# The last 512 tokens of a graph layer in front of a mixture of experts, in pieces of 384 and 128 instead of 256 and 256

## The chip, the cores and the metric

One core of a Trainium2 chip runs the whole program. The metric is the device time of one execution in microseconds. All arrays are fp32.

## The reference

Two residual layers over 4096 tokens of 128 features. The first normalises the tokens, sends them through a linear map and multiplies by a full 4096 x 4096 adjacency matrix. The second routes each token to the best 2 of 64 experts, each a two-layer network with 256 hidden units, and adds their outputs weighted by a softmax over the two logits.

```
h   = layernorm(x) @ W.T + b
x   = x + adj @ h                                  # adj is 4096 x 4096
xf  = layernorm(x)
top, idx = top_k(xf @ Wr + br, 2); gates = softmax(top)
out = sum over the 2 chosen e of gate_e * (relu(xf @ W1[e] + b1[e]) @ W2[e] + b2[e])
x   = x + out
```

## The kernel before

**The product.** The normalised tokens stand in z_sb as 32 tiles of 128 tokens, already in the form of TensorE's weights. The adjacency is worked through in chunks of 512 of its rows, the tokens that come out: 7 whole chunks (0 to 6), and then the last 512 tokens as two tail pieces of 256 (chunks 7 and 8 of the program). For each chunk TensorE runs over the 32 tiles of z_sb and accumulates into one PSUM bank, acc[0] and acc[1] in turn. An fp32 product of one tile shows as two records in the trace, so a chunk or a piece is 64 records: at line 694 with 512 columns streaming, at line 777 with 256. The adjacency lies in adj_sb, 8 slots of 1 MB. SyncE refills a slot as soon as TensorE has used it (the count adj_used). The tail pieces come as 8 further loads of 1 MB (line 262) into the slots that chunk 6 gives up.

**The route.** Each finished chunk of the product goes through a chain between ScalarE, TensorE and VectorE. ScalarE copies the bank to SBUF (357). `back` on TensorE applies the weight matrix (711). VectorE adds the residual (501), takes statistics and normalises (516). `turn_rows` transposes (717), ScalarE copies (361), `route` makes the logits (723). VectorE adds the bias (520), finds the best two (526, 531), makes one-hot rows (538) and their sum (541). `count_ranks` counts on TensorE (731), and a long run of small VectorE instructions (553 to 613) turns the counts into row numbers, slot_of (589), and into the list of which expert each block of 128 rows belongs to. GpSimd then scatters the rows to DRAM, two indirect DMAs for each tile (325). All this is the function `route_chunk` on VectorE. VectorE runs one `route_chunk` after another, in order, since each takes the counts that the one before left.

**What sets the order.** TensorE's program places the four pieces of work for the chunk before at fixed places within the product of the next chunk. In `tail_chunk(c, tiles_before, places)` these are the tile numbers t after which `back`, `turn_rows`, `route` and `count_ranks` are issued: (2, 11, 13, 21) in the first tail piece, where they serve chunk 6 with 4 tiles, and (2, 13, 15, 21) in the second, where they serve chunk 7 with 2 tiles. The pieces of work for chunk 8 come behind the whole product. At t = EXPERTS_AT = 9 of the second tail piece TensorE also issues `turn_experts` (759): it waits until VectorE has ended the route of chunk 6, and turns the list of experts into a row. VectorE waits for that row and copies it (628) before it starts `route_chunk` for chunk 7 (loop at 629), and with the copy SyncE may start to load expert weights (297, 292). The weights of the first turn of 32 blocks lie partly in adj_sb, so SyncE also waits until the first tail piece's product is done (299).

**Behind the routes.** When chunk 8 is routed, `turn_experts` is done again, VectorE copies the rest of the row (632), and TensorE and VectorE add the second layer's bias for the first four chunks (`bias_pair`, 745 and 737; `add_bias`, 622). `bias_pair(0)` comes on TensorE right behind `count_ranks` of chunk 8, and `bias_pair(1)` behind the second `turn_experts`. VectorE then starts on the expert loop with a copy of a transposed block (644). ScalarE loads the rows for the expert loop (385) when all scatters have landed. The expert loop is 128 blocks of a transpose (805) and two layers (812, 822) on TensorE. From the time that block 68 is written, GpSimd gathers the two outputs of each token with 64 indirect DMAs (335), one behind the other, and VectorE sums them (676). The last stores end the program.

Of the kernel before, what the change touches and what calls it, by code (L numbers as in the profile page):

```python
# [17 lines left out]
P = 128  # L18
N = 4096
D = 128  # L20
# [7 lines left out]
CHUNK = TPC * P  # L28
WHOLE = TILES // TPC - 1
TAIL = TPC // 2  # L30
CHUNKS = WHOLE + 2
SLOTS = 8
CPS = TILES // SLOTS
# [33 lines left out]
assert BLOCKS == 128 and BLOCKS % TURN == 0 and TURNS == LATE  # L67


def gnn_moe(nc, x, adj_t, adj_tail, w_t, w_last, b, w_router, b_router, w_experts, b2, consts, out):  # L70
    F32, BF16 = mybir.dt.float32, mybir.dt.bfloat16
    I32, U32 = mybir.dt.int32, mybir.dt.uint32
    ALU, ACT, AX = mybir.AluOpType, mybir.ActivationFunctionType, mybir.AxisListType
# [4 lines left out]
    with ExitStack() as ctx:  # L78
# [106 lines left out]
            return home[:, at * WCOLS + a:at * WCOLS + b]  # L185


        tail_sb = adj_sb[:, :, :, :].rearrange("p s c n -> p s (c n)").rearrange("p s (c n) -> p s c n", n=TAIL * P)

        acc = [ps(f"acc{i}") for i in range(2)]  # L190
        bank = [ps(f"bank{i}") for i in range(6)]
# [32 lines left out]
        def _(sp):  # L224
# [30 lines left out]
                load_chunk(j, j - 1)  # L255
            with sp.Fori(4, WHOLE) as j:
                load_chunk(j, None)
            for c in range(2):
                for h in range(SLOTS // 2):
                    s = c * SLOTS // 2 + h  # L260
                    sp.wait_ge(adj_used, (WHOLE - 1) * SLOTS + s + 1)
                    sp.dma_start(tail_sb[:, s, :, :], adj_tail[c, :, h * 2 * CPS:(h + 1) * 2 * CPS, :]).then_inc(adj_in[s], 16)


            ov = out.rearrange("(t p) d -> p t d", p=P)
            yv = y_dram.ap().rearrange("(l p u) c -> l p u c", u=QUAD, p=P)
# [46 lines left out]
        @block.gpsimd  # L313
        def _(pool):
            pool.memset(b2_sb[:, :, :], 0.0).then_inc(b2_zeroed, 1)
            pool.memset(zeros[:, :], 0.0).then_inc(zeros_set, 1)

            pool.wait_ge(rows_zeroed, 16 * 8)
            for j in range(CHUNKS):
                pool.wait_ge(slots_ready, j + 1)  # L320
                pool.wait_ge(rows_copied, j + 1)
                first, tiles = (j * TPC, TPC) if j < WHOLE else (WHOLE * TPC + (j - WHOLE) * TAIL, TAIL)
                for t in range(first, first + tiles):
                    for k in range(K):
                        pool.indirect_dma_start(  # L325
                            out=rows_dram[:, :], out_offset=bass.IndirectOffsetOnAxis(ap=slot_of[:, k, t:t + 1], axis=0),
                            in_=rows_sb[:, t, :], in_offset=None).then_inc(dispatched, 16)


            for t in range(TILES):  # L330
                written = -(-DONE_AT[t] // QUAD)
                for s in range(QUADS):
                    pool.wait_ge(y_out[s], 16 * (written // QUADS + (s < written % QUADS)))
                for k in range(K):
                    pool.indirect_dma_start(  # L335
                        out=pairs_sb[:, k, t, :], out_offset=None, in_=y_dram[0:written * QUAD * P, :],
                        in_offset=bass.IndirectOffsetOnAxis(ap=slot_of[:, k, t:t + 1], axis=0)).then_inc(pairs_in[t], 16)

        @block.scalar
        def _(act):  # L340

            def root(g):
                gs = slice(g * GROUP, (g + 1) * GROUP)
                act.wait_ge(h_var, g + 1)
                act.activation(h_sd[:, gs], h_mv[:, gs, 1], ACT.Sqrt, bias=eps[:, 0:1]).then_inc(h_sqrt, 1)

            act.wait_ge(small_ready, 1)
            act.activation(early_root[:, :], eps[:, :], ACT.Sqrt)
            for g in range(TILES // GROUP):
                root(g)  # L350


            def chunk(j, par, first, tiles):

                used = SLOTS * (j + 1) if tiles == TPC else SLOTS * WHOLE + SLOTS // 2 * (j - WHOLE + 1)
                act.wait_ge(adj_used, used)
                act.copy(agg_t[:, 0:tiles * P], acc[par][:, 0:tiles * P]).then_inc(agg_copied, 1)  # L357
                act.wait_ge(var_ready, j + 1)
                act.activation(sd[:, 0:tiles], mv[:, 0:tiles, 1], ACT.Sqrt, bias=eps[:, 0:1]).then_inc(sd_ready, 1)
                act.wait_ge(xlnt_done, j + 1)  # L360
                act.copy(xln_t[:, 0:tiles * P], xlnt_ps[:, 0:tiles * P]).then_inc(xlnt_copied, 1)
                act.copy(rows_sb[:, bass.ds(first, tiles), :], xln[:, 0:tiles, :]).then_inc(rows_copied, 1)
                act.wait_ge(gap_ready, j + 1)
                act.activation(ex[:, 0:tiles], gap[:, 0:tiles], ACT.Exp).then_inc(ex_ready, 1)

            with act.Fori(0, (WHOLE - 1) // 2) as jj:
                for par in range(2):
                    chunk(2 * jj + par, par, TPC * (2 * jj + par), TPC)
            chunk(WHOLE - 1, (WHOLE - 1) % 2, TPC * (WHOLE - 1), TPC)
            for c in range(2):  # L370
                chunk(WHOLE + c, (WHOLE + c) % 2, TPC * WHOLE + TAIL * c, TAIL)


            for p in range(PAIRS):
                act.wait_ge(combt_done, p + 1)
                if p >= 1:
                    act.wait_ge(bias_done, p)
                act.copy(combine_t[:, :], combt_ps[:, :]).then_inc(combt_copied, 1)


            rows_v = rows_dram.ap().rearrange("(l p u) c -> l p u c", u=QUAD, p=P)
            AHEAD = QUADS - 1

            def load_rows(load, slot):
                act.dma_start(xb[:, slot, :, :], rows_v[bass.ds(load, 1), :, :, :].rearrange(
                    "o p u c -> p (o u) c")).then_inc(xb_in[slot], 16)

            def relu_turn(i, last):
                for m in range(TURN):
                    n = TURN * i + m  # L390

                    q = m // QUAD
                    if m % QUAD == 3 and (not last or q + AHEAD < RINGS * QUADS):
                        load = RINGS * QUADS * i + q + AHEAD
                        if not isinstance(load, int) or load >= QUADS:
                            act.wait_ge(xbt_done, QUAD * (load - QUADS + 1))
                        load_rows(load, (q + AHEAD) % QUADS)
                    act.wait_ge(wb_in[m], 16 * (i + 1))
                    act.wait_ge(hid_done, n + 1)
                    if not isinstance(n, int) or n >= 2:  # L400
                        act.wait_ge(y_done, n - 1)
                    for f in range(HID // P):
                        last_f = act.activation(  # L403
                            hid_t[:, m % 2, f, :], bank[2 + m % 2][:, f * P:(f + 1) * P], ACT.Relu,
                            bias=weights(m, WCOLS - HID // P + f, WCOLS - HID // P + f + 1))
                    last_f.then_inc(hid_ready, 1)
                    if m == BIAS_AT[2]:
                        act.wait_ge(combt_done, PAIRS + i + 1)
                        act.wait_ge(bias_done, PAIRS + i)
                        act.copy(combine_t[:, 0:CHUNK // 2], combt_ps[:, 0:CHUNK // 2]).then_inc(combt_copied, 1)  # L410

            act.wait_ge(dispatched, 16 * K * TILES)
            for load in range(AHEAD):
                load_rows(load, load)
            relu_turn(0, False)
            with act.Fori(1, TURNS - 1) as i:
                relu_turn(i, False)
            relu_turn(TURNS - 1, True)

        @block.vector  # L420
        def _(dve):
# [205 lines left out]
            dve.wait_ge(experts_turned, 1)  # L627
            dve.tensor_copy(expert_row[0:1, 0:TURN], expert_ps[0:1, 0:TURN]).then_inc(experts_known, 1)
            for c in range(2):
                route_chunk(WHOLE + c, TPC * WHOLE + TAIL * c, TAIL)  # L630
            dve.wait_ge(experts_turned, 2)
            dve.tensor_copy(expert_row[0:1, TURN:BLOCKS], expert_ps[0:1, TURN:BLOCKS]).then_inc(experts_known, 1)
            for c in range(2 * PAIRS):
# [55 lines left out]
        def _(pe):  # L689
# [81 lines left out]
            def tail_chunk(c, tiles_before, places):  # L771
                j = WHOLE + c
                for t in range(TILES):
                    s = c * SLOTS // 2 + t // (2 * CPS)
                    if t % (2 * CPS) == 0:
                        pe.wait_ge(adj_in[s], 16 * (WHOLE + 1))
                    last = pe.matmul(acc[j % 2][:, 0:TAIL * P], z_sb[:, t, :], tail_sb[:, s, t % (2 * CPS), :],  # L777
                                     start=(t == 0), stop=(t == TILES - 1))
                    if t % (2 * CPS) == 2 * CPS - 1:
                        last.then_inc(adj_used, 1)  # L780
                    if t in places:
                        (back, turn_rows, route, count_ranks)[places.index(t)](j - 1, tiles_before)
                    if c == 1 and t == EXPERTS_AT:
                        turn_experts(WHOLE)
# [3 lines left out]
            with pe.Fori(0, (WHOLE - 1) // 2) as jj:  # L788
                chunk(2 * jj + 1, 1)
                chunk(2 * jj + 2, 0)  # L790
            tail_chunk(0, TPC, (2, 11, 13, 21))
            tail_chunk(1, TAIL, (2, 13, 15, 21))
            for piece in (back, turn_rows, route, count_ranks):
                piece(CHUNKS - 1, TAIL)
            bias_pair(0)
            turn_experts(CHUNKS)
            bias_pair(1)
# [96 lines left out]
```

## Time and profile before

| | us |
|---|---|
| median of 3 runs | 445.03 (443.68 to 447.48) |
| the profiled execution | 445.74 |
| its span, first to last instruction | 443.9 |
| outside the span | 1.84 |

The span falls into four stages: the product of the whole chunks until 217.8 us, the tail until the second layer's first block at 276.9 us, the expert loop until about 414 us, and the gathers with the last sums until the end. All times in rows are microseconds from the start of the span, unless a column says ns. A row of the chain of waits gives the work that ended last, followed back from the end of the program: its start, its duration, engine, tile and line, and the number of instructions that follow each other. PE is TensorE, DVE VectorE, ACT ScalarE, POOL GpSimd, SP SyncE. PEclk is the granted clock of TensorE, 1.00 for 2.4 GHz and 0.50 for 1.2 GHz.

### The profile page before, as it was taken

The numbers are of one execution on the slowest core, as the hardware profiler recorded it, in microseconds if no ns is written. First come the engines' busy times: TensorE is split into PE (matmuls) and PEld (weight loads), VectorE is DVE, ScalarE is ACT, GpSimd is POOL, SyncE is SP. The second block draws the span as 40 slices with busy tenths as digits, with TensorE's granted clock in tenths as the row PEclk, the third lists the DMA queues.
The fourth block names the chain that finished last, engine by engine and source line by source line (L and its number), as shares of the span: only waits on it lengthen the run. The fifth ranks groups of instructions, "written<-read, shape, count | busy, mean of one in ns | idle before, by whom it ended". The sixth has DMA issues, their size and how long they took to land.

```text
span 443.9 us, 7672 instructions
## 1 busy us (share of the span) xinstructions
PE 392.4 (88%) x2048; PEld 271.9 (61%) x2048; DVE 238.5 (54%) x1110; ACT 131.7 (30%) x338; POOL 125.7 (28%) x134
## 2 busy tenths in 40 slices
PE   3999999999999999999999755999999999999200
PEld 1444544545545444454687633999999999999200
DVE  5862364373472663633867865454554554786422
ACT  1011201312012112011122220556656656656100
POOL 2000000006742060150335313000000057777773
PEclk9999999999999999999999956899999999999755
DMA  8999999999998788897812992599999999976432
GB/s 317 402 395 425 429 425 426 427 427 425 425 375 310 278 317 289 283 325 285 288 50 61 390 379 96 179 346 367 365 391 390 384 386 386 400 237 194 123 96 60
DMA packets 51500, 139.30 MB, mean 314 GB/s; under 512 B 6929, under 2 KB 15634, under 8 KB 42258
## 3 DMA queue, kind: packets, MB, share of 16 engines
q1 hardware_dynamic: 42770, 122.21, 72.9%
q0 software_dynamic: 4096, 8.40, 6.1%
q10 hardware_dynamic: 4608, 8.39, 5.2%
q8 instruction: 11, 0.18, 0.2%
q14 instruction: 15, 0.12, 0.1%
HBM read 115.90 MB, written 23.07 MB: 313 GB/s over the span
## 4 chain that ended last, share of the span: by engine, by line
PE 80%; DVE 9%; POOL 4%; issue 3%; DMA 2%; POOLq 0%; ACT 0%; SPq 0%; DVEq 0%
PE acc L694 37%; PE bank L812 12%; PE bank L822 12%; PE acc L702 7%; POOL adj_sb L335 4%; PE bank L805 3%; PE acc L777 3%; PE bank L723 2%; PE bank L711 2%; DMA adj_sb<-adj_t 1%; PE acc L737 1%; PE bank L717 1%; DVE x_sb L622 1%; PE bank L731 1%; DVE x_sb L676 1%
## 5 line engine op out<-in xcount | busy, mean ns | idle before, releaser
L694 PE MATMUL acc<-adj_sb,z_sb 128*128 128x512 f32 x384 | 169.7, 594 | 0.0
L325 POOL DMA_INDIRECT dispatched_rows<-rows_sb,slot_of x64 | 62.9, 983 | 206.5 <-DMA dispatched_rows<-zeros 98.5
L694 PEld LDWEIGHTS acc<-adj_sb,z_sb 128*128 128x128 f32 x384 | 71.1, 190 | 80.4 <-issue 80.4
L335 POOL DMA_INDIRECT adj_sb<-expert_rows,slot_of x64 | 60.5, 946 | 105.6 <-DMA expert_rows<-z_sb 89.8
L666 DVE COPY z_sb<-bank 128x128 f32<-128x128 f32 x128 | 37.2, 291 | 54.7 <-PE bank L822 54.6
L403 ACT ACTIVATE hid_t<-bank,adj_sb 128x128 f32<-128x128 f32 x120 | 37.6, 364 | 23.7 <-PE bank L812 23.4
L644 DVE COPY xb_t<-bank 128x128 f32<-128x128 f32 x128 | 36.0, 282 | 4.3 <-PE bank L805 3.7
L822 PE MATMUL bank<-adj_sb,hid_t 128*128 128x128 f32 x240 | 37.0, 276 | 0.0
L812 PE MATMUL bank<-xb_t,adj_sb 128*128 128x128 f32 x240 | 36.8, 276 | 0.1
L805 PE MATMUL bank<-cst,xb 128*128 128x128 f32 x128 | 35.2, 277 | 1.0 <-DMA xb<-dispatched_rows 1.0
L403 ACT ACTIVATE hid_t<-bank,wb 128x128 f32<-128x128 f32 x88 | 27.6, 364 | 28.1 <-PE bank L812 27.7
L702 PE MATMUL acc<-adj_sb,z_sb 128*128 128x512 f32 x64 | 29.4, 623 | 7.3 <-DMA adj_sb<-adj_t 7.3
L676 DVE SCALAR_TENSOR_TENSOR x_sb<-adj_sb,gates,x_sb 128x128 f32<-128x128 f32 x64 | 22.4, 350 | 18.7 <-DMA adj_sb<-expert_rows,slot_of 17.6
L812 PEld LDWEIGHTS bank<-xb_t,adj_sb 128*128 128x128 f32 x240 | 31.5, 191 | 0.7 <-issue 0.6
L520 DVE TENSOR_TENSOR logits<-bank,br_bc 128x256 f32<-128x256 f32 (+1 forms) x9 | 3.6, 395 | 52.5 <-PE bank L723 52.5
L822 PEld LDWEIGHTS bank<-adj_sb,hid_t 128*128 128x128 f32 x240 | 31.5, 191 | 0.0
L357 ACT COPY agg_t<-acc 128x512 f32<-128x512 f32 (+1 forms) x9 | 4.8, 539 | 87.1 <-PE acc L694 68.6
L777 PE MATMUL acc<-adj_sb,z_sb 128*128 128x256 f32 x128 | 29.6, 382 | 0.0
L812 PE MATMUL bank<-xb_t,wb 128*128 128x128 f32 x176 | 28.0, 283 | 0.3 <-DVE xb_t L644 0.3
L822 PE MATMUL bank<-wb,hid_t 128*128 128x128 f32 x176 | 27.7, 281 | 0.0
L702 PEld LDWEIGHTS acc<-adj_sb,z_sb 128*128 128x128 f32 x64 | 12.7, 201 | 23.2 <-issue 14.2
L777 PEld LDWEIGHTS acc<-adj_sb,z_sb 128*128 128x128 f32 x128 | 23.6, 190 | 3.5 <-issue 0.7
(123 smaller groups left out, 444.1 us busy)
## 6 DMA issues: line engine op xcount, KB each, us to landing
adj_sb<-adj_t SPq DMA_DIRECT2D x56, 1024.0 KB, 12.0
adj_sb<-w_experts SPq DMA_DIRECT2D x60, 257.0 KB, 5.5
wb<-w_experts SPq DMA_DIRECT2D x44, 257.0 KB, 5.2
dispatched_rows<-zeros SPq DMA_DIRECT2D x8, 1024.0 KB, 20.3
adj_sb<-adj_tail SPq DMA_DIRECT2D x8, 1024.0 KB, 4.8
xb<-dispatched_rows ACTq DMA_DIRECT2D x32, 256.0 KB, 5.7
expert_rows<-z_sb SPq DMA_DIRECT2D x32, 256.0 KB, 5.5
zeros<-w_experts SPq DMA_DIRECT2D x12, 257.0 KB, 6.4
```

Of the source, the lines that this page charges most:

```text
L325: pool.indirect_dma_start(out=rows_dram[:, :], out_offset=bass.IndirectOffsetOnAxis(ap=slot_of[:, k, t:t + 1], axis=0), in_=rows_sb[:, t, ...
L335: pool.indirect_dma_start(out=pairs_sb[:, k, t, :], out_offset=None, in_=y_dram[0:written * QUAD * P, :], in_offset=bass.IndirectOffsetOnA ...
L403: last_f = act.activation(hid_t[:, m % 2, f, :], bank[2 + m % 2][:, f * P:(f + 1) * P], ACT.Relu, bias=weights(m, WCOLS - HID // P + f, WC ...
L644: dve.tensor_copy(xb_t[:, m % 2, :], bank[m % 2][:, 0:P]).then_inc(xbt_copied, 1)
L666: dve.tensor_copy(y_sb[:, y, :], bank[4 + m % 2][:, 0:D]).then_inc(y_ready, 1)
L676: dve.scalar_tensor_tensor(x_sb[:, t, :], pairs_sb[:, k, t, :], gates[:, k, t:t + 1], x_sb[:, t, :], ALU.mult, ALU.add).then_inc(f_step, 1)
L694: last = pe.matmul(bank_acc[:, :], z_sb[:, c, :], adj_sb[:, s, i, :], start=(c == 0), stop=(c == TILES - 1))
L702: last = pe.matmul(acc[0][:, :], z_sb[:, c, :], adj_sb[:, c // CPS, c % CPS, :], start=(c == 0), stop=(c == TILES - 1))
L777: last = pe.matmul(acc[j % 2][:, 0:TAIL * P], z_sb[:, t, :], tail_sb[:, s, t % (2 * CPS), :], start=(t == 0), stop=(t == TILES - 1))
L805: pe.transpose(bank[m % 2][:, 0:P], xb[:, q, m % QUAD, 0:D], ident).then_inc(xbt_done, 1)
L812: last = pe.matmul(bank[2 + m % 2][:, f * P:(f + 1) * P], weights(m, f * P, (f + 1) * P), xb_t[:, m % 2, :], start=True, stop=True)
L822: last = pe.matmul(bank[4 + m % 2][:, 0:D], hid_t[:, m % 2, f, :], weights(m, HID + f * D, HID + (f + 1) * D), start=(f == 0), stop=(f == ...
```

## The change

The last 512 tokens are cut into a piece of 384 tokens (3 tiles) and one of 128 (1 tile). The product of the first piece streams 384 columns in each record, that of the second 128. The routes of chunks 7 and 8 have 3 tiles and 1 tile. The places of the four pieces of work in the tail move: to (2, 8, 10, 15) in the first piece and to (2, 15, 22, 31) in the second. EXPERTS_AT stays at 9 of the second piece. The loads of the tail are four of 1.5 MB and four of 0.5 MB, from two arrays; each waits until TensorE has used all the slots that it overwrites, so the first one waits for two slots of chunk 6 and not for one.

```diff
+PIECES = (3, 1)
...
-        tail_sb = adj_sb[:, :, :, :].rearrange("p s c n -> p s (c n)").rearrange("p s (c n) -> p s c n", n=TAIL * P)
+        tail_sb = [adj_flat[:, 0:TILES * PIECES[0] * P].rearrange("p (t n) -> p t n", n=PIECES[0] * P),
+                   adj_flat[:, TILES * PIECES[0] * P:TILES * TPC * P].rearrange("p (t n) -> p t n", n=PIECES[1] * P)]
...
-            for c in range(2):
+            per_slot = CPS * CHUNK
+            for c, tail in enumerate((adj_tail, adj_end)):
+                cols = PIECES[c] * P
                 for h in range(SLOTS // 2):
-                    s = c * SLOTS // 2 + h
-                    sp.wait_ge(adj_used, (WHOLE - 1) * SLOTS + s + 1)
-                    sp.dma_start(tail_sb[:, s, :, :], adj_tail[c, :, h * 2 * CPS:(h + 1) * 2 * CPS, :]).then_inc(adj_in[s], 16)
-
+                    end = (c * TILES * PIECES[0] * P) + (h + 1) * 2 * CPS * cols
+                    sp.wait_ge(adj_used, (WHOLE - 1) * SLOTS - (-end // per_slot))
+                    sp.dma_start(adj_flat[:, end - 2 * CPS * cols:end].rearrange("p (c n) -> p c n", n=cols),
+                                 tail[:, h * 2 * CPS:(h + 1) * 2 * CPS, :]).then_inc(adj_in[c * SLOTS // 2 + h], 16)
...
-                first, tiles = (j * TPC, TPC) if j < WHOLE else (WHOLE * TPC + (j - WHOLE) * TAIL, TAIL)
+                first, tiles = (j * TPC, TPC) if j < WHOLE else (WHOLE * TPC + sum(PIECES[:j - WHOLE]), PIECES[j - WHOLE])
...
-                chunk(WHOLE + c, (WHOLE + c) % 2, TPC * WHOLE + TAIL * c, TAIL)
+                chunk(WHOLE + c, (WHOLE + c) % 2, TPC * WHOLE + sum(PIECES[:c]), PIECES[c])
...
-                route_chunk(WHOLE + c, TPC * WHOLE + TAIL * c, TAIL)
+                route_chunk(WHOLE + c, TPC * WHOLE + sum(PIECES[:c]), PIECES[c])
...
-                    last = pe.matmul(acc[j % 2][:, 0:TAIL * P], z_sb[:, t, :], tail_sb[:, s, t % (2 * CPS), :],
+                    last = pe.matmul(acc[j % 2][:, 0:PIECES[c] * P], z_sb[:, t, :], tail_sb[c][:, t, :],
                                      start=(t == 0), stop=(t == TILES - 1))
...
-            tail_chunk(0, TPC, (2, 11, 13, 21))
-            tail_chunk(1, TAIL, (2, 13, 15, 21))
+            tail_chunk(0, TPC, (2, 8, 10, 15))
+            tail_chunk(1, PIECES[0], (2, 15, 22, 31))
             for piece in (back, turn_rows, route, count_ranks):
-                piece(CHUNKS - 1, TAIL)
+                piece(CHUNKS - 1, PIECES[1])
```

## Rows read from the trace of the kernel before

**Rows 1.** The page: busy time by engine, and issues of the tail's loads.

```profile
PE 392.4 (88%) x2048; PEld 271.9 (61%) x2048; DVE 238.5 (54%) x1110; ACT 131.7 (30%) x338; POOL 125.7 (28%) x134
...
adj_sb<-adj_tail SPq DMA_DIRECT2D x8, 1024.0 KB, 4.8
```

**Rows 2.** Chain of waits, 205 to 290 us, first part: start us, us, what.

```profile
217.81 1.29 PE acc L777 x6
219.10 0.91 PE bank L711 x8
...
220.16 0.70 DVE x_sb L501
...
224.02 0.65 PE bank L717 x4
...
225.54 0.93 PE bank L723 x8
226.50 0.44 DVE logits L520
...
230.09 0.58 PE bank L731 x14
230.67 5.69 PE acc L777 x26
...
239.83 0.32 PE bank L759 x2
240.18 0.18 DVE expert_row L628
```

**Rows 3.** Timeline: start us, us, engine, line, operation [idle before <- releaser].

```profile
235.10 0.37 ACT L357 COPY agg_t<-acc 128x256 f32<-128x256 f32 x1 [6.23 <-PE acc L777]
...
239.14 0.15 DVE L613 TENSOR_TENSOR expert_of<-expert_of,le_m 128x1 f32<-128x1 f32 x1
...
241.29 6.14 SPq L292 DMA_DIRECT2D wb<-w_experts  x11
```

**Rows 4.** Chain of waits over the whole span: pace at 512 and 128 columns.

```profile
101.40 6.87 PE acc L694 x16
...
284.89 0.45 PE bank L812 x4
```

**Rows 5.** Chain of waits, 205 to 290 us, second part.

```profile
240.36 0.34 DVE x_sb L501
...
254.57 0.43 DVE x_sb L501
...
257.11 0.70 PE bank L717 x2
...
258.26 1.13 PE bank L723 x4
259.42 0.30 DVE logits L520
...
261.84 0.46 PE bank L731 x5
...
269.39 0.40 PE bank L759 x2
...
271.59 2.05 PE acc L737 x4
273.63 1.72 PE bank L737 x4
...
276.89 0.30 DVE xb_t L644
```

**Rows 6.** Windows of 0.5 us: busy by engine, PEclk, DMA share, GB/s.

```profile
256.50:257.00 0.50, 0.00 (x0) 0.00 (x0) 0.50 (x2) 0.00 (x0) 0.50 (x1) 0.52 1.08 399
...
280.00:280.50 0.50, 0.50 (x5) 0.50 (x5) 0.00 (x0) 0.31 (x2) 0.00 (x0) 0.58 0.12 33
```

**Rows 7.** Timeline of POOL: the first of the 64 gathers at the end.

```profile
358.61 0.97 POOL L335 DMA_INDIRECT adj_sb<-expert_rows,slot_of  x1 [86.40 <-DMA expert_rows<-z_sb]
```

More of the change, by code:

```diff
@@ L67, with gnn_moe @@
 assert BLOCKS == 128 and BLOCKS % TURN == 0 and TURNS == LATE
-def gnn_moe(nc, x, adj_t, adj_tail, w_t, w_last, b, w_router, b_router, w_experts, b2, consts, out):
+def gnn_moe(nc, x, adj_t, adj_tail, adj_end, w_t, w_last, b, w_router, b_router, w_experts, b2, consts, out):
     F32, BF16 = mybir.dt.float32, mybir.dt.bfloat16
@@ L871 @@
     adj_t = adj[:WHOLE * CHUNK].reshape(WHOLE, CHUNK, TILES, P).transpose(0, 3, 2, 1)
-    adj_tail = adj[WHOLE * CHUNK:].reshape(2, TAIL * P, TILES, P).transpose(0, 3, 2, 1)
+    split = WHOLE * CHUNK + PIECES[0] * P
+    adj_tail = adj[WHOLE * CHUNK:split].reshape(PIECES[0] * P, TILES, P).transpose(2, 1, 0)
+    adj_end = adj[split:].reshape(PIECES[1] * P, TILES, P).transpose(2, 1, 0)
     w1 = np.asarray(L0_ffn_W1)
@@ L882 @@
     ins = {
-        "x": x, "adj_t": adj_t, "adj_tail": adj_tail, "w_t": np.asarray(L0_gnn_W).T, "w_last": np.asarray(L0_gnn_W)[:, D - 1], "b": L0_gnn_b, "w_router": L0_ffn_Wr,
+        "x": x, "adj_t": adj_t, "adj_tail": adj_tail, "adj_end": adj_end, "w_t": np.asarray(L0_gnn_W).T, "w_last": np.asarray(L0_gnn_W)[:, D - 1], "b": L0_gnn_b, "w_router": L0_ffn_Wr,
         "b_router": L0_ffn_br, "w_experts": np.concatenate([w1, w2, b1], axis=2), "b2": L0_ffn_b2, "consts": consts,
```

## The prediction

> **What bounds the kernel now.** The page comes first: TensorE is busy for 88% of the span [rows 1], so one expects it to set the time everywhere. The chain of waits says more, since it can be read by stage. Until 239.8 us nearly all of it is TensorE; there VectorE waits for TensorE again and again. From the copy of the expert row at 240.18 the chain stays on VectorE, with short visits to TensorE and ScalarE, until the expert loop's first copy at 276.89 [rows 2, 5]. The timeline of the same stretch shows why: the route of chunk 7 starts at 240.36, ends as that of chunk 8 starts at 254.57, and that one ends as the second `turn_experts` starts at 269.39 [rows 5]. VectorE has no gap between the two routes, and the product of the tail is then no longer the bound. So the change is judged by two numbers: when VectorE can start the route of chunk 7, and how long the routes of chunks 7 and 8 take together.
>
> In the kernel before, the start fits closely. The last instruction of chunk 6's route runs at 239.14 for 0.15 [rows 3], and TensorE reaches `turn_experts` in the second piece at 239.83 [rows 2].
>
> **Price of a record.** 16 records of 512 columns take 6.87 us, 0.429 each; 4 of 128 columns take 0.45, 0.1125 each [rows 4]; 26 of 256 columns take 5.69, 0.219 each [rows 2]. The trace has none of 384 columns. The line through 256 and 512 gives 0.324, which I take, as all three lie on nearly one line; the bounds are 0.219 (no dearer than 256) and 0.429. The whole tail product stays as it was: 64 x (0.324 + 0.1125) = 27.9 us against 128 x 0.219 = 28.0. It only moves: the first piece grows from 14.0 to 20.7 us, the second shrinks to 7.2.
>
> **First piece, from 217.81** [rows 2].
> - 6 records to t = 2: 1.94, `back` at 219.75 (before 219.10), which lasts 0.91 to 220.66; the residual starts 0.15 later, at 220.81.
> - From the residual to the transposes VectorE needs 220.16 to 224.02, 3.86 with 4 tiles: 224.67. TensorE, with 12 records of 3.89 to t = 8, is there at 224.55 and waits 0.1. Transposes 0.65, 4 records 1.30, `route` at 226.62 for 0.93, and the logits are taken up at 227.58, 1.08 later than before.
> - From logits to ranks 226.50 to 230.09, 3.59: 231.17. TensorE's 10 records end at 230.79, so it waits 0.4. Ranks 0.58, to 231.75.
> - 32 records of 0.324 remain: the first piece ends at 242.12. Chunk 6's route ends 9.20 behind the start of its ranks (230.09 to 239.29) [rows 2, 3]: at 240.37.
>
> Before, the second piece's first records were done by 236.36 (the 26 records at 230.67 take in its first 6) [rows 2]. The extra columns of the first piece are thus all paid ahead of the point where VectorE waits.
>
> **Second piece, from 242.12.** 6 records 0.68, to 242.80. ScalarE's copy of the bank, 0.37 for 256 columns [rows 3], fits in beside them. `back` with 3 tiles is 3/4 of 0.91, to 243.48. Then 14 records to t = 9, 1.58, to 245.06; `turn_experts` 0.32; the copy of the row 0.03 and 0.18 later; the residual of chunk 7 at 245.59. Before it was 240.36 [rows 5]: **VectorE starts 5.23 us late**, and idles from 240.37. Even without `turn_experts` in its place it could not start before `back` ends: 243.63, 3.3 late. That wait is new. Behind it on VectorE lie both routes, the bias additions and the expert loop, and SyncE's weight loads (before from 241.29 [rows 3]) start as late as VectorE.
>
> **Route of chunk 7, 3 tiles.** By interpolation between chunk 6 (4 tiles) and chunk 8 (2 tiles). Residual to transposes: 3.86 and 2.54 (254.57 to 257.11 [rows 5]), so 3.20, to 248.79. TensorE has come to t = 15 at 246.73 and stands still for 2.06. Transposes 0.49, 14 records to t = 22 1.58, `route` 3/4 of 0.93: logits at 251.59. Logits to ranks 3.59 and 2.42 (259.42 to 261.84), so 3.0: 254.59. The last 18 records, 2.03, end at 253.59, ahead of it. Ranks to the end 9.20 and 7.50 (261.84 to 269.34, just ahead of 269.39), so 8.35: 262.94. That is 17.35 us; with 2 tiles it was 14.21.
>
> **Route of chunk 8, 1 tile.** Its product has long been done. By the same lines continued to 1 tile: 1.88, then transpose to logits about 1.55 (2.31 with 2 tiles; a single transpose and 2 records of `route` instead of 4 at 1.13), 1.84, 6.65: 11.92, to 274.9. With 2 tiles it was 14.77. What the last piece saves (2.85) the first one costs (3.14): **together 29.3 us against 29.0**. VectorE pays by the tile, and there are still 4.
>
> **Behind the routes** all is as before, 7.55 us from the route's end to the expert loop's copy (269.34 to 276.89 [rows 5]): the row of experts, two bias additions, the second `bias_pair` of 3.77, two more additions. The two scatters fewer of the last chunk lie beside this and are not what the copy waits for. The loop and the 64 gathers, whose first waits for rows that the loop writes [rows 7], move along whole.
>
> The loads of the tail cost nothing: the last slots are free at 217.81, a load lands after 4.8 us [rows 1], and the second piece wants its data only at 242. If that cover were gone, their landing would be the bill.
>
> Sum: 5.23 + 0.32 = +5.55 us. The profiled execution goes from 443.9 to 449.45 of span, with 1.84 outside it 451.3; it lies 0.7 above the median of the runs. On the median of 445.03 the forecast is 450.6, 1.2% slower.
>
> **Rivals.**
> - *The clock falls inside the second piece.* TensorE's granted clock was 0.52 in the window at 256.5 [rows 6], after it had nothing to do behind `back` of chunk 8 until 257.11. Here it stands still for 2.06 us before the transposes, a shorter wait, but one that the kernel before did not have. At half clock the transposes, 14 records and `route` take up to 2.8 us more, and the 18 records after them 4.05, 1.05 more than the 3.0 they hide behind: up to +3.8, 454.4. With half of it, 452.5. [...] The trace speaks against it as far as it goes: the pieces of 256 columns ran at 0.219 without a fall.
> - *The clock is back sooner at the end.* The second `bias_pair` ran at half clock (2.05 + 1.72 [rows 5]) and the clock was low until the window at 280.0 [rows 6]. At full clock the pair would take 1.9 less and the first blocks up to 1.5 less: 447.2. The waits in front of it shrink a little with one tile, so this could be.
> - *Not slower: the long piece costs less than its columns.* Place: the 64 records of 384 columns. At 0.219 each the first piece would end 6.7 us earlier, at 235.4, TensorE would be at `turn_experts` before chunk 6's route ends, and the start would be as before: 445.0. It decides from 0.306 down, where the loss is under 1%. The nearest rows (0.219 and 0.429) are close to proportional, which speaks against it.
> - *The loop gives it back.* If the loop waited for weights or rows, a late start could be partly hidden: 447 or so. But the weight loads start late too, and the loop's chain is TensorE.
>
> **How the numbers follow.** Forecast 0.60 (own range 449.2 to 452), clock falls 0.15, clock back sooner 0.13, cheap long piece 0.06, given back 0.06. I predict 450.5. The range 447.0 to 454.0 takes in both clock cases and leaves out the cheap piece and the ends. A change of under 1%, 4.45 us, can hardly be told from none, as the runs shown spread over 443.68 to 447.48; the forecast lies only 1.1 us beyond that, so a sixth of its chance falls within 1%. Slower: 0.50 + 0.15 = 0.65. Within 1%, from the forecast and the last three cases: 0.10 + 0.12 + 0.05 + 0.04 = 0.31. The rest of these three, 0.04, would be faster.
>
> **What would show it.** In the profile of the changed kernel: line 777's records at 0.32 and 0.11 apart; the first piece's end near 242; an idle stretch of some 5 us on VectorE before line 628, released by TensorE's line 759, which starts near 245; routes of about 17.4 and 11.9 us without a gap between them; the expert loop's first copy at 282.4; then the same lengths as before to the end. The forecast is wrong if line 628 runs before 243, or if the two routes together take much less than 29 us.

## The result, and the profile after

The changed kernel takes 449.44 us (median of 6 runs, 447.23 to 450.49), the kernel before 445.11 on the same occasion: ratio 1.0081, 95% interval 1.0052 to 1.0109. Measured a second time (below) it was 450.18 against 445.28, ratio 1.0123 (1.0092 to 1.0155). The change makes the kernel about 1% slower. The forecast was 450.5, within 447.0 to 454.0.

The profiled execution of the changed kernel has a span of 445.4 us (443.9 before) and a time of 447.23, the lowest of its six. Its chain of waits (start us, us, what; lines have moved by 4):

```profile
218.24 1.94 PE acc L781 x6
...
227.92 0.43 DVE logits L524
...
232.09 11.07 PE acc L781 x38
...
243.99 1.56 PE acc L781 x14
245.56 0.32 PE bank L763 x2
245.90 0.18 DVE expert_row L632
246.08 0.47 DVE x_sb L505
...
249.74 1.56 PE acc L781 x14
...
263.21 0.30 DVE x_sb L505
...
275.17 0.39 PE bank L763 x2
...
277.37 1.10 PE acc L741 x4
278.47 0.88 PE bank L741 x4
...
280.79 0.21 DVE xb_t L648
```

The records of 384 columns take 1.94 / 6 = 0.323 us, those of 128 columns 1.56 / 14 = 0.111. The 38 records at 232.09 are the last 32 of the first piece and the first 6 of the second; less 6 x 0.111 the first piece ends at 242.5. TensorE comes to `turn_experts` at 245.56, and only then can VectorE copy the row (245.90) and start the route of chunk 7 (246.08, against 240.36 in [rows 5]). The route of chunk 8 starts at 263.21 (254.57) and ends ahead of the second `turn_experts` at 275.17 (269.39).

VectorE's waits between 205 and 290 us (who waited for whom, us in total, times, longest) show the wait that is new. After:

```profile
DVE expert_row L632 <- PE bank L763: 5.2, 1, 5.2
```

Before:

```profile
DVE expert_row L628 <- PE bank L759: 0.9, 1, 0.9
```

The copy of the row waited 0.9 us before and waits 5.2 now, for the same instruction of TensorE.

Two things behind the routes are shorter than [rows 5] and [rows 7] have them. The second `bias_pair` takes 1.98 us (277.37 to 279.35) and not 3.77, since in this execution TensorE's clock is at its upper level there. The windows of 4 us that hold it (busy time by engine, PEclk, DMA share, GB/s), after:

```profile
276.00:280.00 4.00, 2.31 (x12) 1.64 (x10) 1.85 (x6) 0.58 (x1) 0.00 (x0) 1.00 0.48 158
```

Before:

```profile
272.00:276.00 4.00, 3.34 (x8) 2.08 (x7) 0.62 (x2) 0.00 (x0) 0.21 (x1) 0.50 0.38 125
```

And GpSimd's first gather starts at 360.04 (358.61 in [rows 7]), only 1.43 us later:

```profile
360.04 0.97 POOL L339 DMA_INDIRECT adj_sb<-expert_rows,slot_of  x1 [84.36 <-DMA expert_rows<-z_sb]
```

Copy by copy VectorE's results of the 128 blocks (line 666 before, 670 after) run a constant 2.7 to 2.8 us behind those of before, from the first block to the last. So the loop itself neither gives anything back nor costs anything; the other 1.4 us lie between the 68th block's result and the landing of its store, for which the gather waits.

To compare profiles, the span is cut at the same seven points in each. The columns: start of the tail (first tail record in the chain of waits); from there to VectorE's residual of chunk 7; the two routes (to the end of chunk 8's last route instruction); to the loop's first copy; to the first block's result; to the first gather; to the end. Starts are those of the timeline.

| kernel | tail starts | to route 7 | two routes | to first copy | to first result | to first gather | to the end | span |
|---|---|---|---|---|---|---|---|---|
| before | 217.81 | 22.47 | 29.06 | 7.55 | 3.66 | 78.06 | 85.27 | 443.9 |
| changed | 218.24 | 27.77 | 29.11 | 5.59 | 2.63 | 76.70 | 85.36 | 445.4 |
| e1, changed, second profile | 217.70 | 27.77 | 29.10 | 6.92 | 2.63 | 76.99 | 85.59 | 446.7 |
| e2, turn_experts early | 218.32 | 26.47 | 29.12 | 7.39 | 3.65 | 77.61 | 85.44 | 448.0 |
| e7, the same | 217.83 | 26.47 | 29.13 | 7.59 | 3.66 | 76.82 | 85.30 | 446.8 |
| e3, before, VectorE late | 218.00 | 27.78 | 28.83 | 7.58 | 2.63 | 78.02 | 85.66 | 448.5 |
| e4, pieces of 128 and 384 | 219.77 | 22.00 | 30.52 | 10.06 | 3.67 | 77.55 | 85.63 | 449.2 |
| e5, before with fillers | 217.10 | 22.48 | 28.05 | 7.44 | 2.64 | 76.52 | 85.47 | 439.7 |
| e6, changed with fillers | 216.93 | 27.95 | 28.77 | 5.78 | 2.64 | 76.56 | 85.57 | 444.2 |
| e8, early with fillers | 216.89 | 26.46 | 28.80 | 5.60 | 2.63 | 77.10 | 85.62 | 443.1 |
| e9, the same | 217.41 | 26.30 | 28.79 | 5.59 | 3.14 | 77.79 | 85.28 | 444.3 |
| e10, the same | 219.56 | 26.48 | 28.79 | 5.59 | 2.64 | 77.27 | 85.37 | 445.7 |
| e11, the same | 218.49 | 26.47 | 28.79 | 5.60 | 2.63 | 76.72 | 85.40 | 444.1 |

### The profile page after: what moved, and what is told of

Read it like the earlier page. It is cut to its first block, busy times and chain, and to the rows that moved or that the text cites. A ratio compares the mean times of both kernels' runs of the same rounds, so it can differ in the third digit from the quotient of the medians.

```text
span 445.4 us, 7674 instructions
## 1 busy us (share of the span) xinstructions
PE 390.1 (88%) x2049; PEld 265.1 (60%) x2049; DVE 238.1 (53%) x1110; ACT 131.3 (29%) x338; POOL 124.8 (28%) x134
## 4 chain that ended last, share of the span: by engine, by line
PE 81%; DVE 8%; POOL 4%; issue 3%; DMA 2%; ACT 0%; POOLq 0%; SPq 0%; DVEq 0%; ACTq 0%
PE acc L698 37%; PE bank L816 12%; PE bank L826 12%; PE acc L706 7%; POOL adj_sb L339 4%; PE acc L781 4%; PE bank L809 3%; PE bank L727 2%; PE bank L715 2%; DMA adj_sb<-adj_t 1%; PE acc L741 1%; PE bank L721 1%; PE bank L735 1%; DVE x_sb L626 1%; DVE x_sb L680 1%
## 5 line engine op out<-in xcount | busy, mean ns | idle before, releaser
L329 POOL DMA_INDIRECT dispatched_rows<-rows_sb,slot_of x64 | 61.9, 967 | 211.0 <-DMA dispatched_rows<-zeros 98.3
L698 PEld LDWEIGHTS acc<-adj_sb,z_sb 128*128 128x128 f32 x384 | 71.1, 190 | 80.3 <-issue 80.3
L524 DVE TENSOR_TENSOR logits<-bank,br_bc 128x256 f32<-128x256 f32 (+2 forms) x9 | 3.6, 395 | 53.2 <-PE bank L727 53.2
L361 ACT COPY agg_t<-acc 128x512 f32<-128x512 f32 (+2 forms) x9 | 4.8, 538 | 88.3 <-PE acc L698 68.6
L781 PE MATMUL acc<-adj_sb,z_sb 128*128 128x384 f32 (+1 forms) x128 | 29.6, 383 | 0.0
L816 PE MATMUL bank<-xb_t,wb 128*128 128x128 f32 x176 | 27.0, 276 | 0.9 <-DVE xb_t L648 0.9
L706 PEld LDWEIGHTS acc<-adj_sb,z_sb 128*128 128x128 f32 x64 | 13.0, 205 | 23.3 <-issue 14.8
L781 PEld LDWEIGHTS acc<-adj_sb,z_sb 128*128 128x128 f32 x128 | 19.5, 191 | 8.1 <-issue 0.7
```

The source lines that it names most:

```text
L329: pool.indirect_dma_start(out=rows_dram[:, :], out_offset=bass.IndirectOffsetOnAxis(ap=slot_of[:, k, t:t + 1], axis=0), in_=rows_sb[:, t, ...
L698: last = pe.matmul(bank_acc[:, :], z_sb[:, c, :], adj_sb[:, s, i, :], start=(c == 0), stop=(c == TILES - 1))
L706: last = pe.matmul(acc[0][:, :], z_sb[:, c, :], adj_sb[:, c // CPS, c % CPS, :], start=(c == 0), stop=(c == TILES - 1))
L781: last = pe.matmul(acc[j % 2][:, 0:PIECES[c] * P], z_sb[:, t, :], tail_sb[c][:, t, :], start=(t == 0), stop=(t == TILES - 1))
L816: last = pe.matmul(bank[2 + m % 2][:, f * P:(f + 1) * P], weights(m, f * P, (f + 1) * P), xb_t[:, m % 2, :], start=True, stop=True)
```

## The experiments

**e1: the changed kernel once more.** No edit.

> The changed kernel once more, unaltered, for a second profile of it. In the first profile VectorE's route of chunk 7 started at 246.08 us (240.36 before, +5.72), the two routes took 29.04 us (28.98), but the way from the route's end to the expert loop's first copy took 5.67 us instead of 7.55, since TensorE's clock was at its high level through the second bias_pair (1.98 instead of 3.77 us), and that execution was the shortest of its six (447.23, the others 449.2 to 450.5). My theory: the start is late by 5 to 6 us whatever the execution, the short way behind the routes was the clock of that one execution. Then this median is 449 to 450.5, and if the second bias_pair shows at 3.5 us or more in the new profile, its span is 447 to 449. The rival: the shorter last piece always brings the clock back in time; then the second bias_pair takes about 2 us again and the time is near 447.

Measured: 450.18 us (6 runs, 448.56 to 452.67), ratio to before 1.0123 (1.0092 to 1.0155). Its chain of waits:

```profile
245.36 0.18 DVE expert_row L632
245.54 0.47 DVE x_sb L505
...
262.67 0.30 DVE x_sb L505
...
274.62 0.39 PE bank L763 x2
...
276.82 1.58 PE acc L741 x4
278.41 1.72 PE bank L741 x4
...
281.57 0.21 DVE xb_t L648
```

The start is again 5.30 us later than before, counted from the start of the tail (27.77 against 22.47), to the hundredth as in the first profile, and the routes are the same. What differs between the two profiles of one kernel is the way behind the routes, 6.92 against 5.59: here most of the second `bias_pair` runs at the lower clock, 3.31 us. So the late start belongs to the kernel, and the short way behind the routes to the execution, as the theory had it. At 3.31 us the `bias_pair` lies just below the 3.5 that the expectation named, and the span of 446.7 just below its 447; both fall between the two cases.

**e2 and e7: `turn_experts` earlier.**

```diff
-            EXPERTS_AT = 9
+            EXPERTS_AT = 29
...
-                    if c == 1 and t == EXPERTS_AT:
+                    if c == 0 and t == EXPERTS_AT:
```

> One line of the changed kernel: turn_experts for chunk 6 is issued behind tile 29 of the first tail piece and not behind tile 9 of the second. VectorE's copy of the expert row then comes at about 241.5 us, and VectorE waits only for the product and back of the first piece: route of chunk 7 from about 244.1 instead of 246.1 us. My theory, that the late start of VectorE is paid one for one: 1.9 us faster than the changed kernel, 447.0 to 448.0, and still 2 to 3 us slower than before. The rival, that the loss lies in the weight loads which start late with the expert row (they start 3.5 us sooner here) would give back more, down to 445.5 to 446. The rival that the start does not matter: 449 to 450.

Measured: 449.75 us (6 runs, 447.70 to 450.97), ratio 1.0097 (1.0067 to 1.0127). Its chain of waits:

```profile
241.45 0.31 PE bank L763 x2
241.76 2.15 PE acc L781 x10
...
244.79 0.57 DVE x_sb L505
...
262.01 0.30 DVE x_sb L505
...
273.97 0.39 PE bank L763 x2
...
281.38 0.21 DVE xb_t L648
```

VectorE starts 1.30 us sooner, counted from the start of the tail, not 1.9, in part since `turn_experts` (0.31 us) now stands itself in front of the product's end. And the time does not show it: 449.75 against the changed kernel's 449.44 and, on the same occasion, 450.18. The expectation of 447 to 448 was missed, and the time is the one that the rival gave by which the start does not matter (449 to 450). The table says where the 1.30 us went in the profiled execution: against e1 the tail starts 0.62 us later, and there are 0.47 us more to the first copy, 1.02 to the first result and 0.62 to the first gather. The second and third of these go with the clock, which was low through all of the second `bias_pair` and the first blocks. The rival that the weight loads matter found nothing either: SyncE issues them from 244.27 (246.48 in e1), and in the traces of the kernel before, of the changed kernel and of e3 no engine waits for one of these loads. e7 is this kernel again, without any fillers in spite of its label:

> The changed kernel with turn_experts behind tile 29 of the first piece, without fillers, for a second profile. Its median was 449.75, no better than the changed kernel, though VectorE's route of chunk 7 started 1.3 us sooner; its mean granted clock was 0.939 to 0.948 (changed kernel 0.944 to 0.950). Theory: the start is again 26.6 us behind the start of the tail, and what is won there is lost behind the routes at the low clock (7.4 us to the first copy, 3.65 to the first block's result). Rival: something else is longer, the loop or the gathers.

Measured: 448.66 us in the single execution. The start lies at 26.47 us once more, and the way behind the routes is 7.59 and 3.66, as long as in the kernel before. That fits the theory: won ahead of the routes, lost behind them. It does not yet show that the clock is the reason; for that both kernels have to be seen at one clock.

**e3: the kernel before, with VectorE late.**

```diff
+            for i in range(13):
+                dve.tensor_tensor(slot_a[:, :, :], slot_b[:, :, :], slot_c[:, :, :], ALU.add).then_inc(pad_step, 1)
+                dve.wait_ge(pad_step, i + 1)
             dve.wait_ge(experts_turned, 1)
...
-            tail_chunk(1, TAIL, (2, 13, 15, 21))
+            tail_chunk(1, TAIL, (2, 27, 29, 31))
```

> The kernel before, with both pieces at 256 tokens, and only VectorE made late: 13 additions on 256 columns, each 0.46 us, stand ahead of its copy of the expert row (239.3 to about 245.3 us instead of a wait until 240.2), and the places of the second piece move to (2, 27, 29, 31) so that TensorE goes on multiplying meanwhile. My theory: 5.1 us late and nothing given back: 449.5 to 451, as the changed kernel or a little above. Rival: the loss of the changed kernel comes from the uneven routes (3 tiles and 1 tile) or from the narrow records, then lateness alone is partly hidden behind it: 445 to 448.

Measured: 451.44 us (6 runs, 450.89 to 455.80), ratio 1.0164 (1.0126 to 1.0203). The timeline of VectorE (start us, us, line, operation, count):

```profile
239.69 5.94 DVE L629 TENSOR_TENSOR slot_a<-slot_b,slot_c 128x256 f32<-128x256 f32 x13 [0.21 <-DVE expert_of L614]
245.67 0.18 DVE L632 CAST expert_row<-bank 1x32 int32<-1x32 f32 x1
245.78 0.40 DVE L502 TENSOR_TENSOR x_sb<-bank,x_sb 128x256 f32<-128x256 f32 x1
```

13 additions of 5.94 us put the residual of chunk 7 27.78 us behind the start of the tail, where the changed kernel has it (27.77). With pieces of 256 and 256 and no record of 384 columns in the program, that alone costs 6.2 us in the medians (4.6 of span in the profiled execution). So the lateness of VectorE is enough for the whole loss, and nothing behind it hides it: the rival of 445 to 448 falls. The copy of the row, and with it the loads of the weights, is as late as in the changed kernel (246.79 against 247.02), but no engine waits for them. The median lies somewhat above the expected 449.5 to 451, and above the changed kernel's. A part of that lies outside the span: 2.3 to 2.5 us in each of the six runs, against 1.8 to 1.9 in those of before and of the changed kernel. By the medians of the spans alone it is 449.1 against 443.4, 5.7 us. Why the program needs more outside the span, and the rest, is open.

**e4: 128 tokens first, then 384.** The pieces of work are placed at (2, 20, 23) in the first piece, and at t = 2 (ranks of chunk 6 and `back` of 7), 15 (`turn_experts`), 18, 19 and 22 in the second. The n-th load of the tail also waits until TensorE has used n slots of chunk 6.

```diff
-PIECES = (3, 1)
+PIECES = (1, 3)
...
-                    sp.wait_ge(adj_used, (WHOLE - 1) * SLOTS - (-end // per_slot))
+                    sp.wait_ge(adj_used, (WHOLE - 1) * SLOTS + max(-(-end // per_slot), c * SLOTS // 2 + h + 1))
...
-            sp.wait_ge(adj_used, SLOTS * WHOLE + SLOTS // 2)
+            sp.wait_ge(adj_used, SLOTS * WHOLE + SLOTS // 2 + 2)
...
-            tail_chunk(0, TPC, (2, 8, 10, 15))
-            tail_chunk(1, PIECES[0], (2, 15, 22, 31))
+            six, seven = (WHOLE - 1, TPC), (WHOLE, PIECES[0])
+            tail_chunk(0, ((2, back, six), (20, turn_rows, six), (23, route, six)))
+            tail_chunk(1, ((2, count_ranks, six), (2, back, seven), (15, turn_experts, (WHOLE,)),
+                           (18, turn_rows, seven), (19, route, seven), (22, count_ranks, seven)))
```

> The changed kernel with the pieces in the other order, 128 tokens first and then 384, and the work of chunks 6 and 7 placed anew so that TensorE does not wait for it. SyncE's loads of weights wait for half of the second piece, since it reaches further down in the adjacency. My theory: the first piece ends at about 227.5 us, turn_experts runs at 239, VectorE starts the route of chunk 7 at 239.3 (240.36 before) and the two routes take 29 us again (11.6 and 17.4), so VectorE's routes end at 268 to 269.5, as before or 1 us sooner. Behind them six scatters instead of four stand ahead of the rows that the expert loop waits for: these then decide and add about 1.5 us. In all 445 to 447.5, within 1% of the kernel before. The rival, that an uneven cut costs by itself whatever its order (5 us): 449 to 451.

Measured: 449.88 us (6 runs, 448.13 to 451.45), ratio 1.0101 (1.0070 to 1.0131). The expectation of 445 to 447.5 was missed, and the time is the one that the rival gave (449 to 451). The chain of waits, and one of TensorE's waits behind 265 us:

```profile
254.60 0.57 DVE x_sb L505
...
270.24 1.09 POOL dispatched_rows L329
...
276.67 2.23 DMA dispatched_rows<-rows_sb,slot_of
...
278.92 2.74 DMA xb<-dispatched_rows
...
282.35 0.30 DVE xb_t L648
```

```profile
PE bank L810 <- DMA xb<-dispatched_rows: 3.5, 1, 3.5
```

VectorE does start on time, 22.00 us behind the start of the tail. But it then waits 1.1 us between the two routes, as chunk 8's product ends late (routes 30.52 in place of 29.06), and behind the routes stand 10.06 us in place of 7.55. There the chain is no longer VectorE's: six scatters, one behind the other from 270.24, their landing, and the load of the rows (278.92), for which TensorE waits 3.5 us. So the uneven cut costs about the same in either order, which is the sum of the rival, but it does so at two different places: the long piece in front makes VectorE late, the long piece behind keeps GpSimd's scatters in front of the loop. My theory had the second effect, but at 1.5 us net. In this profile the two come to 1.46 + 2.51 - 0.47 = 3.5 us; its tail also started 2.0 us later than that of before. All of that arises in the first chunk, far ahead of the edit: TensorE starts it at 8.32 us (7.27 before) and takes 30.34 for its 64 records (29.44). Profiles of one kernel differ there by as much (e10).

**e5 and e6: both kernels with the clock kept up.** TensorE's waits behind the tail are filled with products of the identity, into banks that nobody reads.

```diff
+            def fill(n, target):
+                for _ in range(n):
+                    pe.matmul(target[:, 0:P], ident, ident, start=True, stop=True)
...
-            for piece in (back, turn_rows, route, count_ranks):
-                piece(CHUNKS - 1, TAIL)
+            back(CHUNKS - 1, TAIL)
+            fill(17, bank[5])
+            turn_rows(CHUNKS - 1, TAIL)
+            route(CHUNKS - 1, TAIL)
+            fill(9, bank[5])
+            count_ranks(CHUNKS - 1, TAIL)
             bias_pair(0)
+            fill(17, bank[0])
             turn_experts(CHUNKS)
             bias_pair(1)
+            fill(11, bank[0])
```

e5 is the kernel before with this edit. e6 is the changed kernel with 41, 6, 14 and 0 fillers.

> The kernel before, with idle products of the identity (128 columns, about 0.22 us each at 2.4 GHz, into banks that nobody reads) in TensorE's waits behind the tail: 17 before the transposes of chunk 8, 9 before its ranks, 17 before the second turn_experts, 11 before the expert loop. They only keep the clock up. Theory: the low clock from 256.5 us on costs the kernel before about 0.8 us in the route of chunk 8 and 1.0 us in the first blocks of the expert loop, and nothing in the second bias_pair, since the rows that the loop waits for land hardly earlier: 2 us faster than before, 443 to 444. The rival, that the clock behind the tail costs nothing since the scatters decide: 445. The rival that the fillers delay the work they stand in front of: over 446.

> The changed kernel with the same fillers: 41 before the transposes of chunk 8, 6 before its ranks, 14 before the second turn_experts. Theory: the way from the end of the routes to the loop's first copy is 5.6 us in each execution, as in the first profile and not in the second (6.92), the first block's result 2.6 us behind it: 447 to 448, some 2.5 us faster than the changed kernel's 449.4 to 450.2, and 3.5 to 4.5 us slower than the kernel before with fillers, since VectorE's late start stays. Rival, that the whole loss of the changed kernel is clock: level with the kernel before with fillers.

Measured: e5 442.30 us (9 runs, 441.07 to 445.00), ratio to before 0.9938 (0.9915 to 0.9961); e6 446.75 (11 runs, 445.76 to 448.35), ratio 1.0033 (1.0016 to 1.0050). The mean granted clock was 0.968 to 0.970 in e5 and 0.968 to 0.973 in e6 (0.947 and 0.950 in the first profiles). The windows of 4 us with most of the second `bias_pair`, e5 and then e6:

```profile
268.00:272.00 4.00, 2.76 (x16) 2.35 (x16) 1.68 (x6) 0.58 (x1) 1.92 (x2) 1.00 0.15 49
```

```profile
276.00:280.00 4.00, 2.42 (x11) 1.68 (x12) 1.91 (x6) 0.00 (x0) 0.00 (x0) 1.00 0.66 196
```

The chains of waits, e5:

```profile
239.65 0.34 DVE x_sb L501
...
253.69 0.44 DVE x_sb L501
...
265.77 0.96 POOL dispatched_rows L325
...
269.55 2.23 DMA dispatched_rows<-rows_sb,slot_of
...
271.80 2.73 DMA xb<-dispatched_rows
...
275.08 0.29 DVE xb_t L644
```

e6:

```profile
244.96 0.48 DVE x_sb L505
...
262.08 0.30 DVE x_sb L505
...
271.99 0.96 POOL dispatched_rows L329
...
275.51 3.38 DMA xb<-dispatched_rows
...
279.45 0.28 DVE xb_t L648
```

At one clock the changed kernel is 446.75 - 442.30 = 4.45 us slower, and the two profiles hold the difference almost to the tenth: the start +5.47, the routes +0.72, the way to the first copy -1.66, the rest +0.14, the start of the tail -0.17, in all 4.5. So the rival that the loss is a matter of clock falls. The two scatters fewer behind the last chunk are worth something here: in both chains the scatters, their landing and the load of the rows come last ahead of the loop's first copy, and with one tile that takes 5.78 us from the routes' end, with two 7.44. In the kernel before the higher clock thus wins hardly anything on this way (7.44 against 7.55), since the rows come next. The short way of the first profile of the changed kernel (5.59) needed both, the clock and one tile less to scatter: with the clock alone it is 7.44 (e5), with one tile alone 7.39 and 7.59 (e2, e7). The +0.72 of the routes says that their equal length in the first profiles was also a matter of clock: the route of chunk 8 in the kernel before takes 14.77 us there and 13.94 in e5, that of the changed kernel 11.91 and 11.57.

e5 is the fastest version, 3.1 us faster than the kernel before, where 2 were expected (443 to 444). Against the first profile of before its routes are 1.01 us shorter and its first result comes 1.02 sooner, both named in the expectation. The stretch to the first gather is 1.54 shorter and the tail starts 0.71 sooner; neither was named, and between the four profiles of one kernel (e8 to e11) the first differs by 1.1 us and the second by 2.7.

**e8 to e11: the early `turn_experts` at the same clock.** The edits of e2 and of e6 together.

> The changed kernel with turn_experts behind tile 29 of the first piece, and with the fillers of the changed kernel with fillers. Theory: with the same clock in both, the 1.3 us by which VectorE starts sooner show in the time: 1.3 us faster than the changed kernel with fillers, 446 to 447. Rival, that an earlier start is worth nothing: level with it.

Measured: 446.52 us (12 runs, 444.68 to 448.87), ratio 1.0030 (1.0004 to 1.0057), against 446.75 for e6. In the profile the start is 1.49 us sooner, the stretches from there to the first result are level within 0.2, and the span is 1.1 us shorter. In the medians it is 0.2 us, as the rival had it, and the runs spread over 4. Three more profiles of the same kernel were to show what the spread is made of:

> The changed kernel with turn_experts early and with fillers, unaltered, for a second profile. Its 12 executions lay in two groups, 444.7 to 446.2 and 446.8 to 448.9 us, at nearly the same granted clock; the profiled one, 444.97, was of the lower group. If this one falls in the upper group, the profile shows which stretch holds the 2 to 3 us: the start (first chunk's loads landing), the routes, the way to the first copy (5.60 us in the first profile), the loop until the first gather (77.1 us from the first block's result) or the gathers (85.6 us). Theory: the loop until the first gather, that is, the landing of the 17th store of results, which differed by 1.4 us between the profiles of before and of the changed kernel. Rival: the route stretch, through a transfer that is late because the weight loads start sooner.

> The same once more, for a third profile, with the same two explanations to tell apart: the 17th store's landing (more than 77.1 us from the first block's result to the first gather), or a longer stretch of the routes (more than 28.8 us).

> The same once more, for a fourth profile, with the same two explanations to tell apart: the 17th store's landing (more than 77.1 us from the first block's result to the first gather), or a longer stretch of the routes (more than 28.8 us).

Measured, one execution each: 446.17, 447.52 and 445.91 us (the kernel before took 448.47 in its single execution on this occasion, above its runs of e8's occasion but for one). The routes are 28.79 us in all three, so the rival falls. The stretch to the first gather is 77.79, 77.27 and 76.72 (77.10 in e8): the landing of that store moves by 1.1 us. But in e10, the only one of the upper group, it makes 0.17 us against e8, so the theory does not hold for it; the largest part was in neither explanation. e10 is late before the tail begins, at 219.56 where e8 has 216.89. TensorE's longest wait in e10 and in e8 (us in total, times, longest) is that for the first load of the adjacency:

```profile
PE acc L706 <- DMA adj_sb<-adj_t: 8.5, 1, 8.5
```

```profile
PE acc L706 <- DMA adj_sb<-adj_t: 6.6, 1, 6.6
```

Of the 2.67 us, 1.98 are this wait (the first record starts at 8.55 in e10 and at 6.57 in e8); the rest lies in the first chunk, whose 64 records take 29.91 us and 29.22. From there to the tail the two run alike to 0.01 us. So in these profiles what differs is when the first loads land and when one store lands. Whether the early `turn_experts` is worth its 1.3 to 1.5 us in the time stays open: each profile has it at its place, the medians of e2 and e8 don't show it.

## Why the prediction was right

- **The price of a record** was right: 0.323 measured, 0.324 forecast; 0.111 against 0.1125. The rival of a cheap long piece is out.
- **The first piece** ended 24.3 us behind the start of the tail, as forecast (242.12 - 217.81 = 24.31), with the logits of chunk 6 taken up 9.68 us behind it (227.92 - 218.24; forecast 9.77).
- **The late start of VectorE**, the largest term: forecast 5.23, measured 5.30 in both profiles. The wait that takes the place of 0.9 us of before is 5.2 us, at the line named. e3 shows that it is enough for the loss. That every single microsecond of the start is paid in the time is not shown: for the 1.3 to 1.5 us of e2 and e8 the medians have 0.4 and 0.2.
- **The two routes**: forecast 17.35 and 11.92, measured 17.13 (246.08 to 263.21) and 11.91 (263.21 to 275.12). Their sum is 29.1 against 29.06 before: what the last piece saves the first one costs. In part this is luck: the 14.77 us that the forecast read for two tiles were taken at the lower clock, and at one clock the uneven routes cost 0.72 (e5, e6). The sum also writes +0.32 for this term where its own routes give 3.14 - 2.85 = 0.29, which changes nothing. And "VectorE pays by the tile" is half of it: routes of 1, 2, 3 and 4 tiles take 11.9, 14.3, 17.2 and 19.1 us (rows of chunks 6 to 8 in both kernels), so most of a route is there with the first tile. The sum stayed as both the routes and the tiles stayed the same in number.
- **"Behind the routes all is as before"** is the step that failed, in size. It gave 7.55 us to the first copy and 3.66 more to the first result. The two profiles have 5.59 and 6.92, and 2.63. One part of this is the clock, which was the rival "the clock is back sooner"; it came true in the first profile in full and in the second in part. The forecast gave it 0.13 and took it for a rival of the sum, where it is a chance of each execution; how large a chance, two profiles, each of them the fastest of its six runs, can't tell. Another part are the scatters: the forecast said that two fewer lie beside the path and are not what the copy waits for. That holds for the profile of before. At the higher clock the rows decide in the kernel before (7.44 in e5), and one tile less is worth up to 1.66 us (5.78 in e6).
- **The rest moved along whole**, as forecast, but for the landing of the store ahead of the first gather, 1.1 to 1.4 us sooner in both profiles of the changed kernel. Profiles of one kernel differ by 1.1 us there (e8 to e11), so it is not shown to come of the change.
- **The clock did not fall inside the second piece.** The 14 records behind TensorE's wait for the transposes took 1.56 us (at 249.74), as the 14 ahead of it (at 243.99). TensorE stood still there for 1.79 us (forecast 2.06), and the windows from 244 to 256 us have PEclk 1.00. So the rival "the clock falls inside the second piece" did not come true. Behind the routes the clock did fall, in both kernels (PEclk 0.50 from 260 us on), and the fillers gave back about as much in the one as in the other: 445.4 fell to 442.3, and 449.4 to 450.2 fell to 446.75.

The sum of +5.55 us was thus 0.7 to 1.2 us above the +4.3 and +4.9 of the medians, and the failed step can hold it: in the profiles the way from the routes' end to the first result is 3.0 and 1.7 us shorter than before. At one clock the loss is still 4.45, with 1.66 saved by the scatters and 0.72 lost in the routes; how the clock and the scatters share the excess in the runs without fillers is not shown. The profiles alone, +1.5 and +2.8 us of span, would have told too little: the profiled execution of the changed kernel was the lowest of its six both times, that of before 0.6 us above its median.

## What to carry to other kernels

Where two engines work through pieces in turn, ask which engine is the bound behind the point of the cut. A first piece that keeps the feeding engine busy longer makes the bound engine wait by most of the difference (here 5.3 us for about 6.7 us of further columns). A shorter last piece gives the bound engine nothing back as long as its pieces and their tiles are the same in number; it gives back only what hangs on its own length behind it, here up to 1.66 us of scatters. A wait of a near idle TensorE is worth filling where work at the lower clock stands behind it on the path: here that took 0.6% off the kernel before, while both uneven cuts made it slower.

## What the runs showed of the hardware

The clock behind an idle stretch of TensorE differs from execution to execution of one kernel: the second `bias_pair` took 1.98 us in one profile of the changed kernel (PEclk 1.00 from 276 to 280 us) and 3.31 in the other (0.66). Products of the identity in the waits held the granted clock of e5 and e6 at 1.00 from before the tail until the end of the expert loop (mean of the execution 0.969 in e5, 0.947 in the kernel before). In e9, which like e6 has no filler in the last wait ahead of the loop, it was 0.58 from 280 to 284 us, and the way to the first result took 3.14 us instead of 2.63. No stretch of e5 is longer than that of the kernel before by more than 0.2 us. Two landings move a run by 1 to 2 us each: the first load of the adjacency (TensorE waits 6.6 us for it in e8, 8.5 in e10) and the store in front of the first gather (76.5 to 78.1 us from the first result over all profiles, 76.7 to 77.8 over the four of one kernel).
